# Scores by head halves on the two 64-row tiles of TensorE, and the loops over batches and experts written out

## The chip, the cores and the metric

The kernel runs on one core of a Trainium2 chip. The metric is the device time of one execution in microseconds (us); lower is better.

## The reference, cut to what matters

A cross-attention with 16 heads of 16 channels is followed by a mixture of 32 experts, each token going to its best two.

```python
B, S, SK, D, H, E, K, F = 64, 256, 77, 256, 16, 32, 2, 1024
q = split_heads(layernorm(x) @ wq + bq)          # 16 heads of 16 channels
k, v = split_heads(ctx @ wk + bk), split_heads(ctx @ wv + bv)
logits = einsum('bhqd,bhkd->bhqk', q, k) / sqrt(16) + (1 - mask) * -1e9
attn = softmax(logits) * group_prob
x = x + einsum('bhqk,bhkd->bhqd', attn, v) @ wo + bo
...
probs = softmax(layernorm(x) @ gate_w + gate_b)  # top 2 of 32 experts, capacity 1229 rows each
he = gelu(xe @ w1[e] + b1[e]);  ye = he @ w2[e] + b2[e]
x = x + sum over the two experts of weight * ye
```

## The kernel before, in words

Every operand of a product is split into two float16 parts, high and low, and a product is made of three TensorE matmuls (high by high, high by low, low by high) that add up in one PSUM bank: the helper `three`, lines 726 to 728.

**Attention stage.** One step per batch of 256 query rows, in a software pipeline: in one step TensorE (PE) works on the keys and queries of batch s, the scores and probabilities of s-1, the output projection of s-3, the gate of s-4. The order within a step is written out by hand for each engine (`one_step`), and engines meet only by semaphores. A batch has four units: two tiles of 128 queries by two halves c of the channels, each half with 8 heads. For a unit, `scores` (lines 739 to 757) makes 616 columns (8 heads by 77 keys) in two PSUM banks of 308 columns, `ps_s[:, 0]` for heads 0 to 3 and `ps_s[:, 1]` for heads 4 to 7. The 128 channels of the half are the contracted rows. To keep the heads apart, the keys lie in `kblk` as a block-diagonal matrix: head h has its 16 rows and its 77 columns, all else is zero, so for a bank 64 of the 128 rows meet zeros only. `kblk` is filled by eight DMAs per batch, issued by SyncE (SP) from `kc` (line 380), each after DVE has written the low part of the keys (line 1124). Each bank gets three products with `kblk` and two that add the mask (line 755): ten matmuls of 308 columns for a unit, 512 for each of the three products over the whole kernel. Bank n waits until ACT has finished the exponentials of the same bank of the unit before (`exp_done`, 2u-1+n). Then DVE takes the least of each head (line 1000), ACT makes eight exponentials (line 549), four per bank, POOL multiplies by the group probabilities (line 434), PE transposes them (line 767, `ps_t`), ACT copies them, PE multiplies them by v (line 782, `ps_v`), DVE normalises. POOL also scatters each row of the batch five steps back into an expert's table in memory by indirect DMAs (line 442); the waits for that batch's indices (lines 454 to 459) stand ahead of `group_probs(b, -1)`.

Steps 0 to 7 and 62 to 70 are written out; steps 8 to 61 are a hardware loop (`Fori`) of two steps on every engine. In steps 0 to 6 ACT's queue also fills the expert table (20 DMAs).

**Expert stage.** SP waits until all rows are in the table, then for each expert loads `words` (line 399) and, by one transposing DMA of 1280 rows, `xT` (line 401), the rows with channels on partitions. From the second expert on this waits until all of the up products of the expert before are done. PE makes the up products in three groups of 512, 512 and 205 rows (lines 910 to 922) and the down products of ten row tiles (lines 924 to 940); the wait for `xT` stands ahead of group 0. Experts 0, 1, 30 and 31 are written out on most engines, the others are a hardware loop of two.

Of the kernel before, what the change touches and what calls it, by code (L numbers as in the profile page):

```python
# [30 lines left out]
P = 128  # L31
# [22 lines left out]
MASK_HI, MASK_LO = 30512.0, 5.578125  # L54
GROUPS = [(0, 512), (512, 512), (1024, CAP - 1024)]
UNITS = TT * DC
B_V, B_O, B_G, B_Q, B_K, BW = 0, D, 2 * D, 2 * D + E, 3 * D + E, 4 * D + E
# [57 lines left out]
def moe_kernel(nc, io):  # L115
    ctx = ExitStack()
    with ctx:
# [57 lines left out]
        kc = sb("kc", [P, DC, 2, SK], F16)  # L175
        kblk = sb("kblk", [P, 2, DC, 2, UW], F16)
        q_hi = sb("q_hi", [P, 2, DC, S], F16)
# [97 lines left out]
        w1h_done, w1l_done, w2h_done, w2l_done = sem("w1h_done"), sem("w1l_done"), sem("w2h_done"), sem("w2l_done")  # L275
        xT_loaded, toki_done = sem("xT_loaded"), sem("toki_done")
        ew_done, eww_done, b2x_done, b1e_done = sem("ew_done"), sem("eww_done"), sem("b2x_done"), sem("b1e_done")
# [23 lines left out]
        def steps(eng, one_step):  # L301

            for s in range(FIRST):
                one_step(Batch(s // 2, s % 2))
            with eng.Fori(FIRST // 2, LAST // 2) as pair:
                for odd in range(2):
                    one_step(Batch(pair, odd))
            for s in range(LAST, LAST + LAG):
                one_step(Batch(s // 2, s % 2))
# [19 lines left out]
        def _(sp):  # L329
# [24 lines left out]
            def one_step(s):  # L354
# [20 lines left out]
                if s.exists():  # L375
                    sp.wait_ge(k_lo_done, s.n + 1)
                    if after(UNITS * (s.n - 1)):
                        sp.wait_ge(s_done, UNITS * (s.n - 1))
                    for h in range(HC):
                        sp.dma_start(kblk[DH * h:DH * h + DH, s.par, :, :, SK * h:SK * h + SK],  # L380
                                     kc[DH * h:DH * h + DH, :, :, :]).then_inc(k_spread[s.par], 16)
# [7 lines left out]

            def load_expert(e):  # L390
                if after(e):
                    sp.wait_ge(w1l_done, e)
                    sp.dma_start(w1st[:, :, :], w1_d[e]).then_inc(w1_loaded, 16)
                    sp.wait_ge(w2l_done, e)
                    sp.wait_ge(eww_done, e)
                    sp.dma_start(w2st[:, :, :], w2_d[e]).then_inc(w2_loaded, 16)
                    sp.dma_start(b2in[:, :], b2_d[e]).then_inc(b2_loaded, 16)
                    sp.wait_ge(up_done, len(GROUPS) * FC * e)
                sp.dma_start(words[:, :, :], words_d[e][:, :, D:RW]).then_inc(words_loaded, 16)

                sp.dma_start_transpose(out=xT[:, :, :], in_=rows_d[e][:, 0:2 * D]).then_inc(xT_loaded, 16)

            load_expert(0)
            load_expert(1)
            with sp.Fori(2, E) as e:
                load_expert(e)
            for i in range(NY):
# [4 lines left out]
        def _(pool):  # L412
# [33 lines left out]
            def one_step(s):  # L446
                a, b, c, d, e = s, s.back(1), s.back(3), s.back(4), s.back(5)

                if e.exists():
                    if e.fixed and e.n < FIRST - 5:  # L450

                        for n in range(e.n, e.n + 1 if e.n < FIRST - 6 else NST // 2):
                            pool.wait_ge(filled[n], 16 * (FILL_PARTS + n // (NST // 2 - 1)))
                    pool.wait_ge(idx_done, e.n + 1)
                    pool.wait_ge(first_done, e.n + 1)
                    pool.wait_ge(edl_done, e.n + 1)
                    pool.wait_ge(row_hi_done, e.n + 1)
                    pool.wait_ge(row_lo_done, e.n + 1)
                    pool.wait_ge(tok_done, e.n + 1)
                group_probs(b, -1)  # L460
                if e.exists():
# [64 lines left out]

            one_expert(0, 0)
            one_expert(1, 1)
            with pool.Fori(1, E // 2) as pair:
                for par in range(2):  # L530
                    one_expert(2 * pair + par, par)


        @block.scalar
        def _(act):
# [176 lines left out]
            high_w2(0, 0)  # L712
            one_expert(0, 0, True)
            one_expert(1, 1, True)
            with act.Fori(1, E // 2 - 1) as pair:
                for par in range(2):
                    one_expert(2 * pair + par, par, True)
            one_expert(E - 2, 0, True)
            one_expert(E - 1, 1, False)


        @block.tensor
        def _(pe):
# [15 lines left out]
            def scores(b, j):  # L739
                u = unit(b, j)  # L740
                t, c = j // DC, j % DC
                if j == 0:
                    pe.wait_ge(k_spread[b.par], 16 * HC * (b.pair + 1))
                    pe.wait_ge(q_lo_done, b.n + 1)
                    pe.wait_ge(neg_done, b.n + 1)
                qh, ql = (q[:, b.par, c, P * t:P * t + P] for q in (q_hi, q_lo))
                for n in range(2):
                    if after(u):
                        pe.wait_ge(exp_done, 2 * u - 1 + n)
                    o = ps_s[:, n, 0:HB * SK]  # L750
                    kh, kl = (kblk[:, b.par, c, m, HB * SK * n:HB * SK * (n + 1)] for m in range(2))
                    three(o, qh, ql, kh, kl, True, False)
                    for m in range(2):

                        ins = pe.matmul(o.rearrange("p (h k) -> p h k", h=HB), diag16[:, :],  # L755
                                        bcast(neg[:, b.par, m, t, :], 1, HB), start=False, stop=(m == 1))
# [153 lines left out]
            def up(e, par, g):  # L910
                s0, n = GROUPS[g]
                if g == 0:
                    pe.wait_ge(w1l_done, e + 1)
                    pe.wait_ge(xT_loaded, 16 * (e + 1))
                for f in range(FC):
# [34 lines left out]

            one_expert(0, 0)
            one_expert(1, 1)
            with pe.Fori(1, E // 2) as pair:
                for par in range(2):
                    one_expert(2 * pair + par, par)


        @block.vector
        def _(dve):
# [217 lines left out]
            def split_w1(e, par):  # L1177
                dve.wait_ge(w1h_done, e + 1)
                dve.scalar_tensor_tensor(w1_lo[:, par, :, :], w1st[:, :, :], WS, w1_hi[:, par, :, :], ALU.mult, ALU.subtract).then_inc(w1l_done, 1)
                dve.tensor_scalar(b1e[:, par, :], b1T[:, bass.ds(e, 1), :].rearrange("p a f -> p (a f)"), 1.0, None, ALU.mult).then_inc(b1e_done, 1)  # L1180

# [6 lines left out]
            def weights_of_rows(e, par):  # L1188
# [5 lines left out]
                dve.tensor_copy(toki[:, par, :], words[:, :, 0]).then_inc(toki_done, 1)  # L1194
                dve.tensor_scalar(ew[:, 0, :], words[:, :, 2], cst[:, bass.ds(e + C_E, 1)], 1.0 / WS, ALU.is_equal, ALU.mult)
                dve.tensor_scalar(ew[:, 1, :], words[:, :, 1], 1.0, None, ALU.add)
# [52 lines left out]
            weights_of_rows(0, 0)  # L1249
            one_expert(0, 0, True)  # L1250
            one_expert(1, 1, True)
            with dve.Fori(1, E // 2 - 1) as pair:
                for par in range(2):
                    one_expert(2 * pair + par, par, True)
            one_expert(E - 2, 0, True)
            one_expert(E - 1, 1, False)

# [22 lines left out]
```

## Time and profile before

| | us |
|---|---|
| median of 3 runs | 3039.71 (3039.12 to 3045.68) |
| the profiled execution's own time | 3040.76 |
| its span, first to last instruction | 3038.9 |
| granted TensorE clock, mean share | 0.983 |
| PE busy | 2914.1 (96%) |
| DVE, ACT, POOL busy | 2053.5, 1759.6, 1468.4 |
| DMA, mean | 98 GB/s |

PE's busy time is the union of matmuls whose ends are modelled, so neighbours overlap: how long one holds the engine is seen from the distance of two starts. In rows of time, the first number is the start in us from the span's start, the second the duration of all that the row merges; a bracket gives idle time before it and what ended that. Attention takes the span up to 1341 us, the experts the rest.

### The profile page before, as it was taken

The page shows a single profiled execution, that of the slowest core. Times are in us where ns is not written, and L with a number is a line of the kernel's source. Part 1 is how long each engine was busy: PE and PEld are TensorE (multiplying, and loading weights), DVE is VectorE, ACT ScalarE, POOL GpSimd, SP SyncE. Part 2 cuts the span into 40 slices and gives each one's busy share as a digit, 9 for nine tenths or more (in the row PEclk, how much of TensorE's full clock was granted, in tenths as well). Part 3 has the DMA queues.
Part 4 walks back from the last instruction along what each step waited for, and adds up shares of the span by engine and source line. Part 5 has one row for each costly group of instructions (what it writes and reads, how often), then busy time and mean ns, then how long its engine had stood idle before and what let it go on. Part 6 is the DMA issues. An engine that isn't in the chain of part 4 may idle for free.

```text
span 3038.9 us, 78659 instructions
## 1 busy us (share of the span) xinstructions
PE 2914.1 (96%) x26306; PEld 2316.1 (76%) x26306; DVE 2053.5 (68%) x5399; ACT 1759.6 (58%) x4355; POOL 1468.4 (48%) x1867
## 2 busy tenths in 40 slices
PE   5789999999999999959999999999999999999998
PEld 4678988988988898846767676777767676767676
DVE  4568888888888888746565666666565756566664
ACT  3578888888888888844444444444444444444443
POOL 2356666666666666643424343343434243433333
PEclk8899999999999999979999999999999999999999
DMA  7862222222222222223535344353535353444433
GB/s 277 280 222 86 86 86 85 78 79 81 80 78 72 73 70 76 70 85 65 112 80 105 85 87 103 72 118 69 121 66 118 69 107 83 100 90 82 108 70 44
DMA packets 427426, 297.72 MB, mean 98 GB/s; under 512 B 265814, under 2 KB 366456, under 8 KB 427364
## 3 DMA queue, kind: packets, MB, share of 16 engines
q1 hardware_dynamic: 347412, 186.07, 23.3%
q0 software_dynamic: 57856, 67.12, 12.7%
q10 hardware_dynamic: 22096, 43.75, 4.0%
q8 instruction: 33, 0.54, 0.1%
q14 instruction: 29, 0.24, 0.0%
HBM read 122.24 MB, written 134.74 MB: 85 GB/s over the span
## 4 chain that ended last, share of the span: by engine, by line
PE 84%; issue 4%; DVE 4%; POOL 2%; SPq 2%; DMA 2%; ACT 1%; POOLq 0%; ACTq 0%; DVEq 0%
PE ps_s L726 10%; PE ps_s L728 10%; PE ps_s L727 10%; PE ps_v L782 6%; PE ps_t L728 5%; PE ps_t L727 5%; PE ps_t L726 5%; PE ps_s L755 5%; PE ps_t L767 4%; PE ps_v L727 2%; PE ps_v L726 2%; PE ps_v L728 2%; SPq L380 2%; PE ps_c L726 2%; PE ps_c L727 2%
## 5 line engine op out<-in xcount | busy, mean ns | idle before, releaser
L673 ACT ACTIVATE sb_g<-ps_s,sb_b1e 128x512 f32<-128x512 f32 (+1 forms) x768 | 458.4, 601 | 364.4 <-PE ps_s L728 359.4
L514 POOL TENSOR_TENSOR sb_spare<-sb_spare 1x1 f32<-1x1 f32 x320 | 178.7, 558 | 982.2 <-ACT sb_y L683 982.2
L549 ACT ACTIVATE sb_ex<-ps_s,sb_mn 128x77 f32<-128x77 f32 x2048 | 467.6, 340 | 168.0 <-DVE sb_mn L1000 168.0
L726 PE MATMUL ps_s<-sb_xT,sb_w_hi 128*128 128x512 f16 (+1 forms) x1536 | 519.8, 338 | 29.5 <-DMA sb_xT<-slot_table 19.0
L515 POOL DMA_INDIRECT out_x<-sb_y,sb_toki x320 | 500.6, 1564 | 60.8 <-issue 60.8
L727 PE MATMUL ps_s<-sb_xT,sb_w_hi 128*128 128x512 f16 (+1 forms) x1536 | 518.1, 337 | 0.0
L728 PE MATMUL ps_s<-sb_xT,sb_w_lo 128*128 128x512 f16 (+1 forms) x1536 | 518.1, 337 | 0.0
L683 ACT ACTIVATE sb_y<-sb_z,sb_eww 128x256 f32<-128x256 f32 x320 | 162.4, 508 | 590.0 <-DVE sb_z L1223 590.0
L1212 DVE TENSOR_TENSOR sb_h_lo<-sb_g,sb_h_hi 128x512 f16<-128x512 f32 (+1 forms) x768 | 450.6, 587 | 26.4
L434 POOL TENSOR_TENSOR sb_pg<-sb_ex,sb_gp 128x616 f32<-128x616 f32 x256 | 355.2, 1388 | 191.7 <-DVE sb_idx L1172 144.9
L727 PE MATMUL ps_t<-sb_w_lo,sb_h_hi 128*128 128x256 f16 x1536 | 418.7, 273 | 0.0
L728 PE MATMUL ps_t<-sb_w_hi,sb_h_lo 128*128 128x256 f16 x1536 | 418.7, 273 | 0.0
L726 PE MATMUL ps_t<-sb_w_hi,sb_h_hi 128*128 128x256 f16 x1536 | 418.7, 273 | 0.0
L1210 DVE CAST sb_h_hi<-sb_g 128x512 f16<-128x512 f32 (+1 forms) x768 | 292.6, 381 | 151.2 <-ACT sb_g L673 97.2
L1000 DVE TENSOR_REDUCE sb_mn<-ps_s 128x8 f32<-128x616 f32 x256 | 204.7, 799 | 213.7 <-PE ps_s L755 212.5
L782 PEld LDWEIGHTS ps_v<-sb_v,sb_pT 128*128 128x128 f32 x2560 | 315.0, 194 | 8.3 <-issue 0.6
L782 PE MATMUL ps_v<-sb_v,sb_pT 128*128 128x48 f32 x2560 | 319.2, 272 | 0.5 <-DVE sb_att L1031 0.5
L442 POOL DMA_INDIRECT slot_table<-sb_rows,sb_idx x256 | 262.1, 1024 | 70.6 <-issue 62.3
L726 PEld LDWEIGHTS ps_s<-sb_xT,sb_w_hi 128*128 128x128 f16 x1536 | 150.2, 98 | 176.4 <-ACT sb_g L673 31.5
L1223 DVE TENSOR_TENSOR sb_z<-ps_t,sb_b2x 128x256 f32<-128x256 f32 x192 | 81.5, 424 | 286.7 <-PE ps_t L728 286.7
L728 PEld LDWEIGHTS ps_s<-sb_xT,sb_w_lo 128*128 128x128 f16 x1536 | 150.5, 98 | 121.4 <-issue 1.1
L562 ACT ACTIVATE sb_pT<-ps_t 128x640 f32<-128x640 f32 x256 | 184.5, 721 | 98.4 <-PE ps_t L767 98.4
(175 smaller groups left out, 7054.3 us busy)
## 6 DMA issues: line engine op xcount, KB each, us to landing
slot_table<-sb_h_lo ACTq DMA_DIRECT2D x20, 2072.0 KB, 9.0
sb_w1st<-in_w SPq DMA_DIRECT2D x32, 1024.0 KB, 5.6
sb_w2st<-in_w SPq DMA_DIRECT2D x32, 1024.0 KB, 5.9
sb_xin<-in_x SPq DMA_DIRECT2D x64, 256.0 KB
sb_res<-in_x SPq DMA_DIRECT2D x64, 256.0 KB, 3.1
out_x<-sb_x SPq DMA_DIRECT2D x64, 256.0 KB, 2.1
sb_kblk<-sb_kc SPq DMA_DIRECT2D x512, 9.6 KB, 1.9
out_x<-sb_y,sb_toki POOLq DMA_INDIRECT x320, 4.2
```

Of the source, the lines that this page charges most:

```text
L434: pool.tensor_tensor(pg[:, j % 2, 0:UW].rearrange("p (h k) -> p h k", h=HC), ex[:, j % 2, :].rearrange("p (h k) -> p h k", h=HC), bcast(gp ...
L442: pool.indirect_dma_start(table, bass.IndirectOffsetOnAxis(idx[:, e.par, n:n + 1], 0), rows[:, e.par, t, :], None, bounds_check=last_row, ...
L515: pool.indirect_dma_start(out, bass.IndirectOffsetOnAxis(toki[0:n, par, j:j + 1], 0), y[0:n, i, :], None, compute_op=ALU.add).then_inc(add ...
L549: ins = act.activation(ex[:, j % 2, SK * h:SK * h + SK], ps_s[:, h // HB, SK * (h % HB):SK * (h % HB) + SK], ACT.Exp, bias=mn[:, j % 2, h: ...
L673: act.activation(g32[:, f % 2, 0:n], up_bank(f)[:, 0:n], ACT.Gelu, bias=b1e[:, par, f:f + 1], scale=1.0 / WS).then_inc(gelu_done, 1)
L726: pe.matmul(o, a_hi, b_hi, start=first, stop=False)
L727: pe.matmul(o, a_hi, b_lo, start=False, stop=False)
L728: return pe.matmul(o, a_lo, b_hi, start=False, stop=last)
L782: ins = pe.matmul(o, pT[:, j % 2, P * n:P * n + P], v32[:, bb.par, n, c, :], start=(n == 0), stop=(n == NJ - 1), skip_group_check=True)
L1000: dve.tensor_reduce(mn[:, j % 2, :].rearrange("p (n h) -> p n h", n=2), ps_s[:, :, 0:HB * SK].rearrange("p n (h k) -> p n h k", h=HB), AX. ...
L1210: dve.tensor_copy(h_hi[:, g % 2, f, 0:n], g32[:, f % 2, 0:n]).then_inc(h_hi_done, 1)
L1212: dve.tensor_tensor(h_lo[:, g % 2, f, 0:n], g32[:, f % 2, 0:n], h_hi[:, g % 2, f, 0:n], ALU.subtract).then_inc(h_lo_done, 1)
```

## The change

- `kblk` keeps only 308 columns: heads 0 to 3 in rows 0 to 63, heads 4 to 7 in rows 64 to 127, each at column 77 (h mod 4). The same eight DMAs fill it.
- A score product contracts 64 rows only. Its three products are issued in turn for bank 0 (rows 0 to 63) and bank 1 (rows 64 to 127); the mask products follow, over 128 rows as before. The number of matmuls is the same, ten per unit. All of them now wait for both halves of the exponentials of the unit before.
- On POOL, `group_probs(b, -1)` stands ahead of the waits for the batch five steps back.
- `xT` comes by three transposing DMAs of 512, 512 and 256 rows, with a semaphore each; each waits for the up products of its own group of the expert before. `words` no longer waits for the up products. For expert 0 the first group's rows go ahead of `words`.
- All hardware loops are written out, and addresses by register become constants.

```diff
-        kblk = sb("kblk", [P, 2, DC, 2, UW], F16)
+        kblk = sb("kblk", [P, 2, DC, 2, HB * SK], F16)
...
         def steps(eng, one_step):
 
-            for s in range(FIRST):
-                one_step(Batch(s // 2, s % 2))
-            with eng.Fori(FIRST // 2, LAST // 2) as pair:
-                for odd in range(2):
-                    one_step(Batch(pair, odd))
-            for s in range(LAST, LAST + LAG):
+            for s in range(LAST + LAG):
                 one_step(Batch(s // 2, s % 2))
...
-                        sp.dma_start(kblk[DH * h:DH * h + DH, s.par, :, :, SK * h:SK * h + SK],
+                        sp.dma_start(kblk[DH * h:DH * h + DH, s.par, :, :, SK * (h % HB):SK * (h % HB) + SK],
                                      kc[DH * h:DH * h + DH, :, :, :]).then_inc(k_spread[s.par], 16)
...
-            def load_expert(e):
+            def load_rows(e, g):
+                s0, n = ROW_GROUPS[g]
                 if after(e):
-                    sp.wait_ge(w1l_done, e)
-                    sp.dma_start(w1st[:, :, :], w1_d[e]).then_inc(w1_loaded, 16)
-                    sp.wait_ge(w2l_done, e)
-                    sp.wait_ge(eww_done, e)
-                    sp.dma_start(w2st[:, :, :], w2_d[e]).then_inc(w2_loaded, 16)
-                    sp.dma_start(b2in[:, :], b2_d[e]).then_inc(b2_loaded, 16)
-                    sp.wait_ge(up_done, len(GROUPS) * FC * e)
-                sp.dma_start(words[:, :, :], words_d[e][:, :, D:RW]).then_inc(words_loaded, 16)
-
-                sp.dma_start_transpose(out=xT[:, :, :], in_=rows_d[e][:, 0:2 * D]).then_inc(xT_loaded, 16)
+                    sp.wait_ge(up_done, (len(GROUPS) * (e - 1) + g + 1) * FC)
+                sp.dma_start_transpose(out=xT[:, :, s0:s0 + n], in_=rows_d[e][s0:s0 + n, 0:2 * D]).then_inc(xT_loaded[g], 16)
+
+            for e in range(E):
+                if e == 0:
+                    load_rows(0, 0)
+                    sp.dma_start(words[:, :, :], words_d[0][:, :, D:RW]).then_inc(words_loaded, 16)
+                    load_rows(0, 1)
+                    load_rows(0, 2)
+                    continue
+                sp.wait_ge(w1l_done, e)
+                sp.dma_start(w1st[:, :, :], w1_d[e]).then_inc(w1_loaded, 16)
+                sp.wait_ge(w2l_done, e)
+                sp.wait_ge(eww_done, e)
+                sp.dma_start(w2st[:, :, :], w2_d[e]).then_inc(w2_loaded, 16)
+                sp.dma_start(b2in[:, :], b2_d[e]).then_inc(b2_loaded, 16)
+                sp.dma_start(words[:, :, :], words_d[e][:, :, D:RW]).then_inc(words_loaded, 16)
+                for g in range(len(GROUPS)):
+                    load_rows(e, g)
...
+                group_probs(b, -1)
                 if e.exists():
...
-                group_probs(b, -1)
                 if e.exists():
                     scatter(e, 0)
...
-                qh, ql = (q[:, b.par, c, P * t:P * t + P] for q in (q_hi, q_lo))
+                if after(u):
+                    pe.wait_ge(exp_done, 2 * u)
+                products = [(q_hi, 0), (q_hi, 1), (q_lo, 0)]
+                for i in range(3):
+                    q, m = products[i]
+                    for n in range(2):
+                        rows_n = slice(HB * DH * n, HB * DH * (n + 1))
+                        pe.matmul(ps_s[:, n, 0:HB * SK], q[rows_n, b.par, c, P * t:P * t + P], kblk[rows_n, b.par, c, m, :],
+                                  start=(i == 0), stop=False)
                 for n in range(2):
-                    if after(u):
-                        pe.wait_ge(exp_done, 2 * u - 1 + n)
-                    o = ps_s[:, n, 0:HB * SK]
-                    kh, kl = (kblk[:, b.par, c, m, HB * SK * n:HB * SK * (n + 1)] for m in range(2))
-                    three(o, qh, ql, kh, kl, True, False)
                     for m in range(2):
-
-                        ins = pe.matmul(o.rearrange("p (h k) -> p h k", h=HB), diag16[:, :],
+                        ins = pe.matmul(ps_s[:, n, 0:HB * SK].rearrange("p (h k) -> p h k", h=HB), diag16[:, :],
                                         bcast(neg[:, b.par, m, t, :], 1, HB), start=False, stop=(m == 1))
...
-                    pe.wait_ge(xT_loaded, 16 * (e + 1))
+                pe.wait_ge(xT_loaded[g], 16 * (e + 1))
```

## Rows read from the trace of the kernel before

**Rows 1.** The page: PE's busy time, and the chain that ended last, by engine.

```profile
PE 2914.1 (96%) x26306; PEld 2316.1 (76%) x26306; DVE 2053.5 (68%) x5399; ACT 1759.6 (58%) x4355; POOL 1468.4 (48%) x1867
...
PE 84%; issue 4%; DVE 4%; POOL 2%; SPq 2%; DMA 2%; ACT 1%; POOLq 0%; ACTq 0%; DVEq 0%
```

**Rows 2.** Busy time of engines in two stretches: two attention steps, and the experts.

```profile
600.00:638.65 38.65, 38.25 (x441) 34.77 (x438) 31.09 (x98) 31.95 (x101) 25.76 (x39) 1.00 0.28 79
...
1400.00:3000.00 1600.00, 1590.21 (x11775) 1137.26 (x11774) 1003.93 (x2151) 703.10 (x1103) 612.55 (x612) 1.00 0.45 92
```

**Rows 3.** Groups of instructions: the first score product, with PE's idle time before it.

```profile
L726 PE MATMUL ps_s<-sb_kblk,sb_q_hi 128*128 128x308 f16 x512 | 152.6, 298 | 37.8 <-DMA sb_kblk<-sb_kc 36.9 <-ACT sb_ex L549 0.6 <-issue 0.2
```

**Rows 4.** Timeline of PE in one attention step, 603 to 618 us.

```profile
603.78 0.29 PE L726 MATMUL ps_s<-sb_kblk,sb_q_hi 128*128 128x308 f16 x1
...
604.46 0.29 PE L726 MATMUL ps_s<-sb_kblk,sb_q_hi 128*128 128x308 f16 x1
...
605.13 1.21 PE L782 MATMUL ps_v<-sb_v,sb_pT 128*128 128x48 f32 x10
...
607.13 0.71 PE L767 MATMUL ps_t<-sb_cst,sb_pg 128*128 128x128 f32 x5
607.68 0.29 PE L726 MATMUL ps_s<-sb_kblk,sb_q_hi 128*128 128x308 f16 x1
...
612.11 0.29 PE L726 MATMUL ps_s<-sb_kblk,sb_q_hi 128*128 128x308 f16 x1
...
613.43 0.18 PE L869 MATMUL ps_c<-sb_picks,sb_ones 128*128 128x32 f16 x1
...
615.17 0.63 PE L880 MATMUL ps_b<-sb_cst,sb_att 128*128 128x128 f32 x4 [0.20 <-DVE sb_q_lo L1144]
...
618.13 0.29 PE L726 MATMUL ps_s<-sb_kblk,sb_q_hi 128*128 128x308 f16 x1
```

**Rows 5.** Timeline of DVE and ACT in the same step.

```profile
605.33 0.80 DVE L1000 TENSOR_REDUCE sb_mn<-ps_s 128x8 f32<-128x616 f32 x1 [0.66 <-PE ps_s L755]
...
606.16 1.83 ACT L549 ACTIVATE sb_ex<-ps_s,sb_mn 128x77 f32<-128x77 f32 x8 [0.42 <-DVE sb_mn L1000]
...
608.58 0.69 DVE L1112 TENSOR_TENSOR sb_xnT_lo<-ps_b,sb_xnT_hi 128x512 f16<-128x512 f32 x1 [0.74 <-ACT sb_xnT_hi L622]
...
610.77 0.28 DVE L1124 SCALAR_TENSOR_TENSOR sb_kc<-ps_a,sb_kc 128x154 f16<-128x154 f32 x1
```

**Rows 6.** SP's timeline in this step; kblk DMAs' landing times, 400 to 1200 us.

```profile
611.08 5.11 SPq L380 DMA_DIRECT2D sb_kblk<-sb_kc  x8
...
DMA to landing us min/median/max: 1.8/1.9/1.9
```

**Rows 7.** Step 62, written out: PE's wait, landings; instruction queue, 1255:1345 and whole span.

```profile
  PE ps_s L726: 0.6, 1
...
DMA to landing us min/median/max: 1.8/1.9/3.2
...
q8 instruction: 6, 0.10, 0.5%
...
q8 instruction: 33, 0.54, 0.1%
```

**Rows 8.** SP's timeline in step 3, among the table's fill.

```profile
99.16 10.49 SPq L380 DMA_DIRECT2D sb_kblk<-sb_kc  x8
```

**Rows 9.** Start of the experts (timeline), and POOL's wait (waits of the whole span).

```profile
1352.40 0.39 SPq L399 DMA_DIRECT2D sb_words<-slot_table  x1
1352.84 5.34 SPq L401 DMA_TRANSPOSE sb_xT<-slot_table  x1
...
1360.40 0.59 PE L726 MATMUL ps_s<-sb_xT,sb_w_hi 128*128 128x512 f16 x1 [19.03 <-DMA sb_xT<-slot_table]
...
POOL sb_pg L434 <- DVE sb_idx L1172: 144.9, 59, 2.7
```

**Rows 10.** Waits between 1400 and 3000 us: the only one of PE.

```profile
PE ps_s L726 <- ACT sb_g L673: 9.6, 30, 0.3
```

More of the change, by code:

```diff
@@ L55 @@
 GROUPS = [(0, 512), (512, 512), (1024, CAP - 1024)]
+ROW_GROUPS = [(0, 512), (512, 512), (1024, ROWS - 1024)]
 UNITS = TT * DC
@@ L275, in moe_kernel @@
         w1h_done, w1l_done, w2h_done, w2l_done = sem("w1h_done"), sem("w1l_done"), sem("w2h_done"), sem("w2l_done")
-        xT_loaded, toki_done = sem("xT_loaded"), sem("toki_done")
+        xT_loaded, toki_done = [sem(f"xT_loaded{g}") for g in range(len(GROUPS))], sem("toki_done")
         ew_done, eww_done, b2x_done, b1e_done = sem("ew_done"), sem("eww_done"), sem("b2x_done"), sem("b1e_done")
@@ L388, in _ @@
                 sp.wait_ge(x1_stored[par], 16 * NB // 2)
-            def load_expert(e):
+            def load_rows(e, g):
+                s0, n = ROW_GROUPS[g]
                 if after(e):
-                    sp.wait_ge(w1l_done, e)
-                    sp.dma_start(w1st[:, :, :], w1_d[e]).then_inc(w1_loaded, 16)
-                    sp.wait_ge(w2l_done, e)
-                    sp.wait_ge(eww_done, e)
-                    sp.dma_start(w2st[:, :, :], w2_d[e]).then_inc(w2_loaded, 16)
-                    sp.dma_start(b2in[:, :], b2_d[e]).then_inc(b2_loaded, 16)
-                    sp.wait_ge(up_done, len(GROUPS) * FC * e)
-                sp.dma_start(words[:, :, :], words_d[e][:, :, D:RW]).then_inc(words_loaded, 16)
-                sp.dma_start_transpose(out=xT[:, :, :], in_=rows_d[e][:, 0:2 * D]).then_inc(xT_loaded, 16)
[L403 to L406, printed above, removed]
+                    sp.wait_ge(up_done, (len(GROUPS) * (e - 1) + g + 1) * FC)
[13 more added lines that the diff above has]
+                sp.dma_start(b2in[:, :], b2_d[e]).then_inc(b2_loaded, 16)
+                sp.dma_start(words[:, :, :], words_d[e][:, :, D:RW]).then_inc(words_loaded, 16)
+                for g in range(len(GROUPS)):
+                    load_rows(e, g)
             for i in range(NY):
@@ L525, in one_expert @@
                     add_tile(e, par, j)
[L527 to L531, printed above, removed]
+            for e in range(E):
+                one_expert(e, e % 2)
         @block.scalar
@@ L712, in _ @@
             high_w2(0, 0)
[L713 to L719, printed above, removed]
+            for e in range(E):
+                one_expert(e, e % 2, e + 1 < E)
         @block.tensor
@@ L949, in one_expert @@
                     down(e, par, j)
[L951 to L955, printed above, removed]
+            for e in range(E):
+                one_expert(e, e % 2)
         @block.vector
@@ L1179, in split_w1 @@
                 dve.scalar_tensor_tensor(w1_lo[:, par, :, :], w1st[:, :, :], WS, w1_hi[:, par, :, :], ALU.mult, ALU.subtract).then_inc(w1l_done, 1)
-                dve.tensor_scalar(b1e[:, par, :], b1T[:, bass.ds(e, 1), :].rearrange("p a f -> p (a f)"), 1.0, None, ALU.mult).then_inc(b1e_done, 1)
+                dve.tensor_scalar(b1e[:, par, :], b1T[:, e, :], 1.0, None, ALU.mult).then_inc(b1e_done, 1)
             def split_w2(e, par):
@@ L1194, in weights_of_rows @@
                 dve.tensor_copy(toki[:, par, :], words[:, :, 0]).then_inc(toki_done, 1)
-                dve.tensor_scalar(ew[:, 0, :], words[:, :, 2], cst[:, bass.ds(e + C_E, 1)], 1.0 / WS, ALU.is_equal, ALU.mult)
+                dve.tensor_scalar(ew[:, 0, :], words[:, :, 2], cst[:, C_E + e:C_E + e + 1], 1.0 / WS, ALU.is_equal, ALU.mult)
                 dve.tensor_scalar(ew[:, 1, :], words[:, :, 1], 1.0, None, ALU.add)
@@ L1249, in _ @@
             weights_of_rows(0, 0)
[L1250 to L1256, printed above, removed]
+            for e in range(E):
+                one_expert(e, e % 2, e + 1 < E)
 NAMES = {"x": "x", "ctx": "ctx_1024", "gp": "fside_BxSxS2_0", "mask": "mask_BxSxS2_ik1",
```

## The prediction

> **What bounds the kernel now.** I read the page first: PE is busy for 96% of the span and holds 84% of the chain that ended last [rows 1]. As ends of matmuls are modelled, I then looked at two stretches: in two attention steps PE is busy for 38.25 of 38.65 us, in the experts for 1590 of 1600, while ACT and DVE stand at 32 and 31 of 38.65 [rows 2]. So both stages are PE's, and a matmul taken off it is time, until the next chain of waits closes. The timeline shows what a matmul costs. A bank's five products of 308 columns take from 603.78 to 604.46, and the unit's ten until 605.13: 1.35 us, 0.131 to 0.135 each, though each row says 0.29 [rows 4]. The distance between starts is the price; the 0.16 beyond it is a tail that the next matmul covers. A step lasts 19.32 us (half of 38.65).
>
> **The score products.** The change keeps ten matmuls a unit, but two 64-row products of different banks can run side by side. If they do, six slots become three: 3 x 0.131 = 0.39 us a unit, and the block is 0.92 instead of 1.31. Four units would give 1.57 us a step. Not all of that is had; I follow the step from block to block, counting from the start of the first.
> - Block 0 to block 1: only PE's work lies between, and the exponentials end in time (0.92 + 0.2 to DVE + 0.80 + 0.03 + 1.83 = 3.78, and PE comes some 4.6 after the start). Gain 0.39.
> - Block 1 to block 2: today it takes from the end of block 1, 605.13, to 607.68, that is 2.55 us of PE's work. The loop through DVE and ACT takes longer: least from 605.33, exponentials from 606.16 for 1.83, so 607.99 [rows 4, 5], about 0.06 more to PE. Today block 2's first bank asks only for half of them, so nothing waits; now both banks wait for all: 608.05 less 607.68 is a stall of 0.37. Gain 0.39 - 0.37, say 0.04 with rounding.
> - Block 2 to block 3: today 607.68 to 612.11. DVE's work on the queries (608.58 + 0.69 = 609.27) is ready when the least of block 2 is wanted, so the exponentials of unit 2 end 2.9 us after the block, and PE has 3.1 us of work. Gain 0.39.
> - Block 3 to the next block 0: from 613.43 (end) to 618.13. PE's wait of 0.20 for `q_lo`, behind the least of block 3 on DVE, stays as it is [rows 4]. Gain 0.39.
>
> Together 1.22 us: the step would be 18.10.
>
> **A second chain, the DMAs of `kblk`.** The low part of the keys is ready at 610.77 + 0.28 = 611.05. SP issues eight DMAs in 5.11 us, and the last lands 1.9 us after its own issue, about 1.25 after the end of the eight: 617.44, while PE comes at 618.13 [rows 4 to 6]. The slack is 0.64 us. Between `kc` and that block PE loses 0.39 (block 3) and no more, so 0.2 to 0.3 us is left. It is enough while landings take 1.9.
>
> **Loops written out.** For PE's own work this costs nothing: the experts of either form run at the same rate, with no wait but 30 of 0.3 us for ACT [rows 10]. But written-out code is fetched: the instruction queue shows 6 transfers in 90 us of such code against 33 in the whole span. In step 62, the first written out again, the last `kblk` DMA lands 3.2 us after its issue, and PE waits 0.6 [rows 7]; in the loop from 400 to 1200 us no landing passes 1.9 [rows 6]. I read this as a fetch ahead of it on a DMA engine, at 1.3 us. Fetches at about 13 us, and a window of some 1.5 us where one hurts, give one step in four or three; a hit costs up to 1.3 less the slack. I take 0.2 us a step as a mean; bounds 0 (never) and 1.15 (always: 17.9 + 1.35 = 19.25 a step).
>
> **Changing between 64 and 128 rows.** Each unit goes from 128-row products to 64-row products and back: 8 changes a step. No row shows one. The lower bound is 0: where PE goes from float32 transposes to float16 products (607.13 to 607.68 for five, 0.11 each) nothing is lost [rows 4]; a gain is excluded, as a change adds no work that could be saved. The upper bound is the tail that a neighbour no longer covers plus a weight load of 0.10 that nothing hides: 0.29 - 0.13 + 0.10 = 0.26. I take 0.04, near the row of the other kind of change, the only one there is: 0.32 us a step. "TensorEngine Tiling (Array Packing)" of the Trainium skill, section "Tiling Modes", says that changing the tiling mode, not just the tile, drains the engine. No row here can show it; by it the price would lie at the tail, 0.16, or above, which is the second rival below.
>
> **Steps and the sum.** Steps 8 to 63: 19.32 becomes 18.10 + 0.32 + 0.20 = 18.62, 0.70 x 56 = 39 us. Steps 0 to 6 are bound by `kblk` (9 to 11 us for eight issues, among the fill of the table [rows 8], and 36.9 us of waiting [rows 3]); only the way from block 0 to `kc` gets shorter, by three blocks less the stall, 0.80, less six changes: 0.56 x 7 = 4 us.
>
> **`xT` in three parts.** At the start PE waits 19.03 us for one transposing DMA of 1280 rows: issued from 1352.84 for 5.34, landed 2.1 later [rows 9]. With 512 rows first, ahead of `words`, issue starts at 1352.40, ends after 0.4 x 5.34 = 2.14, lands at 1356.7: 3.6 us gained. After that nothing: PE has no wait for `xT` [rows 10], so the earlier transposes save waits of SP only; they are the same bytes, and the later `words` of expert 0 are wanted only when the first gelu is done.
>
> **POOL's reordering.** POOL loses 144.9 us in 59 waits, 2.5 each, for the indices before `group_probs(b, -1)` [rows 9]. PE wants that product some 4 us later, behind block 0, proj and gate, so I count 0; its cover is that distance. The two indirect DMAs that are passed come at most 0.4 us later, and only SP at the end of the stage waits for such.
>
> Sum: 39 + 4 + 3.6 = 47. The profiled execution took 3040.76, so 2994; the median of the runs is 1.05 lower, so 2993.
>
> **The rivals.**
> 1. *Nothing lost.* A change of rows costs 0 and fetches rarely hit: 18.10 to 18.30 a step, 57 to 68 us, with 5.6 and 3.6: 2962 to 2973. For it: PE hides its other changes. Chance 0.25.
> 2. *The change of rows is dear (slower).* PE must empty and load anew before and after each block of 64-row products. At 0.26 the step is 18.10 + 2.08 = 20.18, 0.86 x 56 = 48 lost, 0.77 x 7 = 5 lost, 3.6 gained: 3090. It decides from 77.5 / (8 x 56 + 6 x 7) = 0.158 us a change. At 0.16, the tail alone, nothing is left: 3042. That rival is for the slower side at 0.12, for no change at 0.09.
> 3. *The pairs run one behind the other*, so the change doesn't do what it says: the block stays 1.31, block 2 waits 0.37, +21 us, less 3.6: 3057. Against it: they share neither rows nor bank. Chance 0.09. "TensorE: Matmul & The Clock Gate" of the skill, Part 3, has row tiles starting about 4 ns apart; no row here shows a pair.
> 4. *`kblk` takes over.* Each step is hit by a fetch: 19.25, 0.07 x 56 = 4, with 5 and 3.6: 3028. For it: the one step shown of written-out code away from the fill was hit [rows 7]. Chance 0.10.
>
> **How the numbers follow.** The forecast has 0.35 (2980 to 3015), rival 1 0.25, rival 4 0.10: faster 0.70. No change (within 0.2%, 6 us, about what a measurement of this kernel can tell) 0.09. Slower: 0.12 + 0.09 = 0.21. For 8 in 10 the range goes from rival 1's lower end (2962, and 4 for a rounding of 0.07 a step: 2958) to the even case with as much above it, 3045; rivals 2's dear end and 3 stay out.
>
> **What would show it.** In the changed kernel's timeline: two L-lines of 64-row products starting within some 10 ns and pairs 0.13 us apart; a block of 0.92 us or little more, where every excess is the change of rows; a wait of PE of 0.4 us before block 2 for the exponentials; starts of block 0 at 18.6 us; waits of PE for `kblk` in some steps, next to instruction transfers; the first `xT` wait 15.4 instead of 19.0. The prediction is wrong if the block stays at 1.3 us, if waits for `kblk` come every step, or if experts no longer follow each other at PE's rate.

## The result, and the profile after

The changed kernel takes 3024.45 us (median of 4 runs, 3022.55 to 3025.95) against 3040.96 for the kernel before beside it: a ratio of 0.9945, interval [0.9933, 0.9957]. It is faster by 16.5 us. The forecast had the direction, and its range (2958 to 3045) holds the time, but it wanted 47 us: the gain is about a third of that.

The page of the kernel after: span, busy time, PE's clock by fortieths, the instruction queues, and the chain by engine [rows 1].

```profile
span 3024.2 us, 71858 instructions
PE 2878.1 (95%) x26306; PEld 2212.0 (73%) x26306; DVE 2052.7 (68%) x5399; ACT 1764.0 (58%) x4355; POOL 1465.4 (48%) x1867
PEclk8789999999999999979999999999999999999999
q8 instruction: 210, 3.44, 0.5%
q14 instruction: 140, 1.15, 0.1%
PE 79%; DVE 5%; SPq 5%; ACT 4%; issue 3%; DMA 3%; POOL 0%; ACTq 0%; DVEq 0%; POOLq 0%
```

PE still bounds the kernel, but its part of the chain fell from 84% to 79%. The instruction queue q8 carries 210 transfers, where it carried 33 [rows 7].

PE's timeline in a step after; compare [rows 4].

```profile
602.34 0.74 PE L762 MATMUL ps_t<-sb_cst,sb_pg 128*128 128x128 f32 x5
603.01 0.44 PE L746 MATMUL ps_s<-sb_kblk,sb_q_hi 64*128 64x308 f16 x4
603.29 0.29 PE L746 MATMUL ps_s<-sb_kblk,sb_q_lo 64*128 64x308 f16 x2
603.51 0.72 PE L750 MATMUL ps_s<-sb_neg,sb_diag 128*128 128x308 f16 x4
604.08 1.21 PE L777 MATMUL ps_v<-sb_v,sb_pT 128*128 128x48 f32 x10
...
606.09 0.71 PE L762 MATMUL ps_t<-sb_cst,sb_pg 128*128 128x128 f32 x5
607.00 0.44 PE L746 MATMUL ps_s<-sb_kblk,sb_q_hi 64*128 64x308 f16 x4 [0.21 <-ACT sb_ex L547]
...
611.26 0.44 PE L746 MATMUL ps_s<-sb_kblk,sb_q_hi 64*128 64x308 f16 x4
...
612.30 0.18 PE L864 MATMUL ps_c<-sb_picks,sb_ones 128*128 128x32 f16 x1
...
614.05 0.63 PE L875 MATMUL ps_b<-sb_cst,sb_att 128*128 128x128 f32 x4 [0.20 <-DVE sb_q_lo L1136]
...
617.43 0.44 PE L746 MATMUL ps_s<-sb_kblk,sb_q_hi 64*128 64x308 f16 x4 [0.27 <-DMA sb_kblk<-sb_kc]
```

The pairs run side by side. Four products with `q_hi` take from 603.01 to 603.29, two slots of 0.14; in the unmerged records the two of a pair start 3 ns apart. But 0.22 us lie between the start of the last pair (603.29) and that of the first mask product (603.51), where a slot is 0.13; and the first pair starts 0.20 after the last transpose (602.806 in the unmerged records), where 0.109 is usual. Each change of rows costs 0.09 to 0.10. The block is 1.07 us instead of 1.35 (block 1 of both), and not 0.92.

DVE and ACT in the same step; compare [rows 5].

```profile
604.28 0.80 DVE L992 TENSOR_REDUCE sb_mn<-ps_s 128x8 f32<-128x616 f32 x1 [0.56 <-PE ps_s L750]
...
605.11 1.84 ACT L547 ACTIVATE sb_ex<-ps_s,sb_mn 128x77 f32<-128x77 f32 x8 [0.32 <-DVE sb_mn L992]
```

The exponentials end at 606.95, and block 2 loads its first weights at 607.00: PE waits 0.21 for them. The wait that was forecast is there.

PE's waits from 214 to 1290 us after (total, times, longest), and in a second fence the landings of the `kblk` DMAs from 400 to 1200 us.

```profile
PEld ps_s L746 <- DMA sb_kblk<-sb_kc: 16.8, 28, 2.1
PE ps_s L746 <- ACT sb_ex L547: 11.8, 56, 0.2
PE ps_b L875 <- DVE sb_q_lo L1136: 11.0, 56, 0.2
PE ps_s L746 <- DMA sb_kblk<-sb_kc: 10.5, 19, 1.9
```
```profile
DMA to landing us min/median/max: 1.9/1.9/4.0
```

Landings reach 4.0 us, where none passed 1.9 [rows 6]. The records of single DMAs tie that to the fetches: in 18 of the 22 steps longer than 18.95 us a transfer of 8 or 16 KB of instructions starts between 1.5 us before the end of the eight issues and the block; where 16 KB start at that end (615.09, for 1.09 us, against an end at 615.21) the block is late, as at 617.43 above. In 11 of the 34 other steps one is there too, mostly of 8 KB and 0.4 us, or too late to hurt. One of the four long steps without a transfer was not long by `kblk` itself: behind PE's longest wait for it (1.89 us, up to 292.5) PE ran at 1.2 GHz from 294.7 to 298.1 (granted clock 0.50), and block 0 to block 1 took 1.6 us more. That the transfers and the late DMAs meet on one DMA engine is a reading; the records do not name the engine.

Step 6 (steps are numbered here by the batch whose scores they make, from its block 0 on) with its clock: the window of 192 to 214 us after and its first part alone, then that of 192.6 to 212 before. The granted clock is the first number behind the last bracket.

```profile
192.00:214.00 22.00, 21.54 (x219) 17.80 (x219) 15.49 (x49) 14.43 (x48) 10.84 (x18) 0.84 0.54 175
...
192.26:199.09 6.83, 6.83 (x37) 5.21 (x34) 3.33 (x9) 1.84 (x8) 2.50 (x6) 0.50 0.97 333
```
```profile
192.60:212.00 19.40, 19.20 (x220) 17.46 (x221) 14.97 (x49) 14.40 (x48) 11.28 (x18) 1.00 0.64 205
```

Both kernels come out of a wait for `kblk` at 192 us (2.6 us after, 2.8 before). Before, PE stayed at 2.4 GHz, and block 1 followed block 0 in 4.98 us. After, the clock fell to 1.2 GHz right behind the wait, from 192.3 to 199.1 us, and it took 8.04.

The start of the experts after; compare [rows 9].

```profile
1346.63 0.59 PE L719 MATMUL ps_s<-sb_xT,sb_w_hi 128*128 128x512 f16 x1 [15.97 <-DMA sb_xT<-slot_table]
```

**Where the time went**, between the two profiled spans (3038.9 and 3024.2, 14.7 apart): from block 0 of step 7 to that of step 63, 56 steps, it took 1084.0 us and takes 1071.5, 12.5 gained; the start of block 0 of step 7 is 2.3 later (211.91, 214.20); the wait for `xT` is 3.1 shorter; expert 0 is 0.9 shorter (54.57, 53.69) and the others the same (52.07 each); the last steps and the end give 0.5. Expert 0 varies by that much without the change: over all the traces below it takes 54.0 to 54.8 with one `xT` DMA and 53.7 to 54.8 with three.

### The profile page after: what moved, and what is told of

It is laid out like the page before. It is cut to its first block, busy times and chain, and to the rows that moved or that the text cites. A ratio compares the mean times of both kernels' runs of the same rounds, so it can differ in the third digit from the quotient of the medians.

```text
span 3024.2 us, 71858 instructions
## 1 busy us (share of the span) xinstructions
PE 2878.1 (95%) x26306; PEld 2212.0 (73%) x26306; DVE 2052.7 (68%) x5399; ACT 1764.0 (58%) x4355; POOL 1465.4 (48%) x1867
## 4 chain that ended last, share of the span: by engine, by line
PE 79%; DVE 5%; SPq 5%; ACT 4%; issue 3%; DMA 3%; POOL 0%; ACTq 0%; DVEq 0%; POOLq 0%
PE ps_s L719 9%; PE ps_s L721 8%; PE ps_s L720 8%; PE ps_t L721 6%; PE ps_t L719 6%; PE ps_t L720 6%; PE ps_s L750 5%; SPq L376 5%; PE ps_s L746 4%; PE ps_v L777 4%; ACT sb_ex L547 3%; DVE sb_mn L992 3%; PE ps_v L719 3%; PE ps_v L721 3%; PE ps_v L720 3%
## 5 line engine op out<-in xcount | busy, mean ns | idle before, releaser
L719 PEld LDWEIGHTS ps_s<-sb_xT,sb_w_hi 128*128 128x128 f16 x1536 | 149.9, 98 | 173.3 <-ACT sb_g L671 32.0
L720 PEld LDWEIGHTS ps_s<-sb_xT,sb_w_hi 128*128 128x128 f16 x1536 | 150.4, 98 | 118.1 <-issue 0.6
```

Source lines behind the costliest of these rows:

```text
L719: pe.matmul(o, a_hi, b_hi, start=first, stop=False)
L720: pe.matmul(o, a_hi, b_lo, start=False, stop=False)
```

## The experiments

Ratios are to the kernel before on the same chip (3039.9, 3040.7 and 3040.8 us in the three sets). Two figures of each trace carry most verdicts, and this table has them: the undisturbed attention step, and the time from block 0 of step 7 to that of step 63, with what it has beyond 56 such steps.

```
kernel        code         step    beyond   steps 7 to 63   median
before        loops       19.32      2.0       1084.0       3040.96
tile_only     loops       18.88      1.8       1059.2       3015.84
undo_tile     written out 19.32     14.1       1096.1       3049.32
after         written out 18.89     13.8       1071.5       3024.45
klo_after     written out 18.88      3.2       1060.7       3013.75
pool_undo     written out 18.88     12.4       1069.8       3022.35
xt_one        written out 18.89     11.9       1069.6       3025.55
masks_first   loops       18.78      2.1       1053.9       3009.89
best2         loops       18.78      0.6       1052.4       3005.37
```

### The products alone, and everything but the products

tile_only: the kernel before, its loops kept, with the products and the narrow `kblk`.

```diff
+                if after(u):
+                    pe.wait_ge(exp_done, 2 * u)
+                products = [(q_hi, 0), (q_hi, 1), (q_lo, 0)]
...
+                        pe.matmul(ps_s[:, n, 0:HB * SK], q[rows_n, b.par, c, P * t:P * t + P], kblk[rows_n, b.par, c, m, :],
+                                  start=(i == 0), stop=False)
```

> The kernel before with the 64-row score products and the narrow kblk alone; loops, xT and POOL's order as before. Theory A (a change between 64 and 128 rows costs 0.09 us, and the written-out loops cost about 13 us by instruction fetches that delay the kblk DMAs): steps of 18.89 us in the whole loop instead of 19.32, so 0.43 x 56 = 24 us less than before, with the start of the kernel uncertain by 3: about 3017, less than the changed kernel. Theory B (all that is missing of the gain lies in the changes of rows, and written-out loops are free): steps of 19.1 as the changed kernel has in the mean, about 3028.

undo_tile: the changed kernel with the old products and the wide `kblk`.

> The changed kernel with the score products of before (128 rows, wide kblk, a wait per bank); written-out loops, xT in three parts and POOL's order stay. Theory A: steps of 19.32 that no fetch hits and longer ones where a fetch comes before the last kblk DMA, 10 to 14 us in sum, less 3 for xT: 3047 to 3052, slower than before. Theory B: only xT's 3 us: 3038.

Measured: tile_only 3015.84 us, 0.9917 [0.99, 0.9934]; undo_tile 3049.32 us, 1.0027 [1.0018, 1.0037]. PE's waits for `kblk` from 214 to 1290 us, first of tile_only, then of undo_tile:

```profile
PE ps_s L753 <- DMA sb_kblk<-sb_kc: 1.5, 3, 0.9
```
```profile
PE ps_s L719 <- DMA sb_kblk<-sb_kc: 9.3, 17, 1.3
```

Theory A holds. Of the change only the products bring anything in the steps: 24.9 us with loops (1084.0 less 1059.2), 24.6 without (1096.1 less 1071.5), 0.44 a step. Writing the loops out costs 12.1 and 12.3 us there (1096.1 less 1084.0, 1071.5 less 1059.2). The steps where PE does not wait for `kblk` are equally long in either form but for one, so it is lateness of `kblk`, and in the changed kernel's profile 1.6 us of it the stretch at 1.2 GHz behind the longest such wait. The slack when nothing disturbs is 0.6 us, with the old products as with the new.

### `xT` in three parts, loops kept

xt_only: the kernel before with the three transposing DMAs, a semaphore each, and `words` ahead of them.

```diff
-                sp.dma_start_transpose(out=xT[:, :, :], in_=rows_d[e][:, 0:2 * D]).then_inc(xT_loaded, 16)
+                sp.dma_start_transpose(out=xT[:, :, s0:s0 + n], in_=rows_d[e][s0:s0 + n, 0:2 * D]).then_inc(xT_loaded[g], 16)
...
-                    pe.wait_ge(xT_loaded, 16 * (e + 1))
+                pe.wait_ge(xT_loaded[g], 16 * (e + 1))
```

> The kernel before with xT in three parts (and words no longer behind the up products) alone, loops kept. Both theories: the first wait for xT falls from 19.0 to about 16, nothing else moves: 3 to 4 us less than before, 3037.

Measured: 3112.42 us, 1.0234 [1.0217, 1.0251]: a miss of 75 us. Its attention is that of before (1083.4 for its 56 steps) and its first wait for `xT` 15.99. The experts lost it. Its timeline of PE at the start of one, the windows behind that start and of 1600 to 2900 us, and of the latter the instruction queue and PE's wait:

```profile
1572.08 0.61 PE L737 MATMUL ps_s<-sb_xT,sb_w_hi 128*128 128x512 f16 x1 [3.37 <-issue]
1572.47 0.63 PE L738 MATMUL ps_s<-sb_xT,sb_w_hi 128*128 128x512 f16 x1
1572.90 0.63 PE L739 MATMUL ps_s<-sb_xT,sb_w_lo 128*128 128x512 f16 x1
```
```profile
1572.00:1582.00 10.00, 9.93 (x33) 3.96 (x34) 4.20 (x8) 3.05 (x5) 0.00 (x0) 0.70 0.28 34
1600.00:2900.00 1300.00, 1251.77 (x9143) 886.52 (x9141) 771.20 (x1664) 542.90 (x855) 480.27 (x480) 0.98 0.46 90
```
```profile
q8 instruction: 108, 1.77, 0.5%
```
```profile
PE ps_s L737 <- issue: 40.4, 12, 3.5
```

PE's loop holds two experts, and each of the twelve rounds in this window begins with 3.4 us in which PE waits for nothing that the profile shows, and then products of 512 columns start 0.43 us apart for a while (1.2 GHz) where they start 0.21 apart otherwise. The kernel before fetched nothing in this stretch; this one fetches nine times a round. Two waits per expert, with the arithmetic of their values, were added to the loop on PE, nothing else there; SP's loop has the three DMAs as well, and written out (after, other experts 52.07) these cost nothing. I read this as a loop body that no longer stays in PE's instruction memory; no run shows that memory or its size. That the number of instructions does it, and not their place, wasn't tried apart.

### `xT` by one DMA again, and POOL's order

xt_one: the changed kernel with one transposing DMA per expert, behind `words`. pool_undo: the changed kernel with `group_probs(b, -1)` behind the waits again.

> The changed kernel with xT by one transposing DMA per expert again (all else kept, loops written out). Theory A (the three parts are worth only the earlier start of expert 0, 3.06 us of PE's wait there and 0.88 in expert 0 itself): 3024.4 + 3 to 4 = 3028, PE's first wait for xT 19.0 again, the other experts at 52.07. Rival: three DMAs instead of one also cost something in each of the 31 other experts, hidden so far, so that one DMA gives it back: 3024 or less.

> The changed kernel with POOL's group probabilities behind the waits for the batch five steps back again. Theory A (PE wants that product some 4 us later, so the order is worth nothing): 3024.4 within 3 us, no wait of PE for the group probabilities. Rival: with a step shorter by 0.43 us the old order would be late for PE, so the reordering is what keeps a step at 18.89: above 3030, a wait of PE for them in each step.

Measured: xt_one 3025.55 us, 0.9948 [0.9932, 0.9965]; pool_undo 3022.35 us, 0.9941 [0.9925, 0.9958]. In xt_one's profile PE waits 18.84 us for `xT` and expert 0 takes 54.77, 3.9 us more in all than after, and the other experts 52.07. That is the number of theory A, but only the wait, 2.9 us, is the three parts' doing: expert 0 takes 54.58 in pool_undo and 54.26 in undo_tile, which have the three parts too, so its 1.1 us is scatter. That the median is only 1.1 higher comes from attention, where this kernel reached step 7 1.3 us earlier and lost 1.9 less beyond the undisturbed steps, 1.6 of it the stretch at 1.2 GHz that it doesn't have. pool_undo has that luck too (2.3 and 1.4), has no wait of PE for the group probabilities, and its step is 18.88: the order on POOL is worth nothing that can be seen. As xt_one has the same attention as the changed kernel, 3 us of a profile can come from the place of the code or from the run alone; whether any part of pool_undo's is POOL's stays open.

### More slack for `kblk`

klo_after: the changed kernel, with the low part of the keys on DVE directly behind the least of unit 2, not behind the work on the queries.

```diff
                 if b.exists():
                     least(b, 2)
+                if a.exists():
+                    dve.wait_ge(k_hi_done, a.n + 1)
+                    dve.scalar_tensor_tensor(kc[:, :, 1, :], ...).then_inc(k_lo_done, 1)
```

> The changed kernel with DVE's low part of the keys moved up, from behind sums(1) and the second aggregation to just behind the least of unit 2, so that the eight kblk DMAs start some 0.8 us earlier. Theory A (the waits for kblk are the price of fetches, and 0.6 us of slack lets them through): with 1.4 us of slack most of the 13 us of such waits go, and the first seven steps, bound by kblk, get 0.8 us shorter each: about 3006 to 3010. Theory B (waits for kblk do not matter): 3019 to 3024.

Measured: 3013.75 us, 0.9911 [0.9894, 0.9927], 10.7 us below the changed kernel, but not the 3006 to 3010 of theory A: the first seven steps gave 1.5 us (block 0 of step 7 at 212.7 instead of 214.2), not 0.8 each. The eight DMAs start 0.8 us earlier in the step (11.09 us after block 0 instead of 11.92). PE's wait for them from 214 to 1290 us:

```profile
PE ps_s L746 <- DMA sb_kblk<-sb_kc: 1.7, 5, 0.5
```

The fetches are as many (75 of q8 between 400 and 1200 us, 74 in the changed kernel), but they hardly reach PE any more: 0.8 us of slack gives back 10.8 of the 12.3 us in the 56 steps. So the cost of the written-out code is that a DMA with little slack comes late, not the fetch as such.

### The price of a change of rows

six_changes: tile_only with the mask products between the pairs, so that a unit changes six times and not twice. The ten products are the same.

```diff
+                    if i < 2:
+                        for n in range(2):
+                            pe.matmul(ps_s[:, n, 0:HB * SK].rearrange("p (h k) -> p h k", h=HB), diag16[:, :],
+                                      bcast(neg[:, b.par, i, t, :], 1, HB), start=False, stop=False)
```

> On tile_only: the mask products stand between the pairs (pair, two masks, pair, two masks, pair), so that a unit has six changes between 64 and 128 rows instead of two; the same ten products. Theory A (0.09 us a change, on PE's path in every unit): 4 x 4 x 0.09 = 1.45 us a step more, steps of 20.3 and 93 us in all: about 3108. Theory D (the 0.09 is a price of the first product's weights only, hidden in between): under 3050.

Measured (one execution): 3111.55 us, a step of 20.55. A block in its timeline:

```profile
475.40 0.31 PE L753 MATMUL ps_s<-sb_kblk,sb_q_hi 64*128 64x308 f16 x2
475.64 0.44 PE L757 MATMUL ps_s<-sb_neg,sb_diag 128*128 128x308 f16 x2
476.01 0.31 PE L753 MATMUL ps_s<-sb_kblk,sb_q_hi 64*128 64x308 f16 x2
476.25 0.44 PE L757 MATMUL ps_s<-sb_neg,sb_diag 128*128 128x308 f16 x2
476.62 0.31 PE L753 MATMUL ps_s<-sb_kblk,sb_q_lo 64*128 64x308 f16 x2
476.86 0.19 PE L871 MATMUL ps_c<-sb_picks,sb_ones 128*128 128x32 f16 x1
```

From its first product to what follows it takes 1.46 us, where this block takes 1.06 in tile_only: four more changes, 0.10 each. This is the size read at the edges of a block, so it is the price of a change in general, not something of float32 next to float16. The step agrees (1.67 us for 16 more changes, 0.104 each), but by two things that cancel: three blocks now end in 64-row products ahead of float32 products, which costs 0.10 more (see masks_first), and PE's waits for the exponentials and for `q_lo` shrink by 0.2 and 0.1.

masks_first: tile_only with the four mask products first, those of bank 0 after half of the exponentials.

```diff
+                for n in range(2):
+                    if after(u):
+                        pe.wait_ge(exp_done, 2 * u - 1 + n)
+                    for m in range(2):
+                        pe.matmul(ps_s[:, n, 0:HB * SK]..., diag16[:, :], ..., start=(m == 0), stop=False)
```

> On tile_only (3015.8 us, steps of 18.88): the four mask products go ahead of the three pairs, those of bank 0 after the exponentials of bank 0 alone. Theory A (block 2 stands and waits for the exponentials, and each side of a block pays 0.09 for the change of rows whatever the order): up to two mask products, 0.26 us, are done during the wait, so a step is 18.63 to 18.70 and the time about 3003. Theory C (the wait at block 2 is not on the path, or the order of products changes their price): within 3 of tile_only.

Measured: 3009.89 us, 0.9897 [0.988, 0.9913], 6 us below tile_only, where theory A wanted 13 and the rival none. Of the step's two waits of 0.20 us the one for the exponentials is gone, and block 1 to block 2 takes 3.79 instead of 3.97. That for `q_lo` is only halved, to 0.09, too short for the list of waits: the transposes behind it still start 0.147 us after `q_lo` is ready. The other side is in its timeline:

```profile
608.79 0.69 PE L750 MATMUL ps_s<-sb_neg,sb_diag 128*128 128x308 f16 x4
609.42 0.44 PE L757 MATMUL ps_s<-sb_kblk,sb_q_hi 64*128 64x308 f16 x4
609.70 0.29 PE L757 MATMUL ps_s<-sb_kblk,sb_q_lo 64*128 64x308 f16 x2
609.92 1.32 PE L784 MATMUL ps_v<-sb_v,sb_pT 128*128 128x48 f32 x10
```

Its v products, behind the pairs now, take 1.32 us instead of 1.21: the second of them starts 0.15 behind the first, where 0.04 is usual. Three blocks are followed by v products and give back 0.09 each (0 and 2 take 4.89 and 4.36 us to the next, 4.81 and 4.27 in tile_only), and the step is 0.10 shorter. A change of rows costs more with float32 products behind it: behind block 3, where small float16 products follow, the second starts only 0.01 later than in tile_only.

### Not in turn

not_in_turn: tile_only, with the three products of bank 0 issued first, then the three of bank 1.

> On tile_only: the three products of bank 0, then the three of bank 1, instead of in turn. Theory A (two 64-row products overlap only when they are neighbours in the order of issue): five slots of 0.135 instead of three, 0.27 us a unit, steps of 19.9 to 20.0, about 3085. Rival (the queue brings products of the other rows forward on its own): as tile_only, 3016. Rival (rows never overlap at a change of bank): six slots, 3110.

Measured (one execution): 3017.22 us, a step of 18.91 against 18.88. A block in its timeline:

```profile
472.59 0.44 PE L753 MATMUL ps_s<-sb_kblk,sb_q_hi 64*128 64x308 f16 x4
472.86 0.30 PE L753 MATMUL ps_s<-sb_kblk,sb_q_lo 64*128 64x308 f16 x2
473.09 0.73 PE L757 MATMUL ps_s<-sb_neg,sb_diag 128*128 128x308 f16 x4
```

By the order of issue the first `q_lo` product is the third of six. Yet two slots pass before it, and 0.23 after it come the masks: the block has the form of the one with pairs. Unmerged, the products of the two halves start 9 to 11 ns apart, three times. So the products of bank 1 start ahead of earlier ones of bank 0; issuing in turn is not what makes the pairs. The order of issue is that of the kernel's text; the records do not show it by themselves.

### What beats both kernels

best2: loops kept, with tile_only, masks_first and klo_after together, and `xT` in three parts for expert 0 alone, in code that is written out on PE anyway, on semaphores of its own.

```diff
+                if not after(e):
+                    pe.wait_ge(xT_first[g], 16)
...
+            load_first()
-            load_expert(0)
```

> The kernel before with its loops kept, and with: the 64-row products and the narrow kblk, mask products first, the low part of the keys moved up on DVE, and xT in three parts for expert 0 alone, on semaphores of its own, so that the loop of PE gets no instruction more. Theory A: masks_first (about 3003) less 5 for the first seven steps less 3 for xT: 2995, better than both kernels. Rival (the chain through DVE gets longer by the low part moved up): above masks_first.

Measured: 3005.37 us, 0.9882 [0.9866, 0.9899]: 19 us below the changed kernel and 35.4 below the one before beside it. I expected 10 us more of a gain. It gains 4.5 on masks_first: 3 us of the shorter wait (15.6), 1.5 in the 56 steps, where the loops had little lateness to take away, and 1.3 in the first seven, where 5 were expected, less 0.7 by the scatter of expert 0. Its step is 18.78 as there.

## Why the prediction was right or wrong

**What bounds the kernel: right.** PE's matmuls set the step, and what was taken off PE became time until the loop through DVE and ACT closed.

**The pairs: right.** They start 3 ns apart, as "TensorE: Matmul & The Clock Gate" of the Trainium skill, Part 3, has it (about 4 ns). Six slots became three (of 0.14 us). Rival 3 is out: it wanted 3057.

**The change of rows: the step that failed.** "I take 0.04, near the row of the other kind of change, the only one there is." Read from the timeline it is 0.09 (0.20 - 0.109 and 0.22 - 0.131), from six_changes 0.10, so eight changes a step take 0.7 to 0.8 us and not 0.32. The nearest row was of another kind: between float32 transposes and float16 products all 128 rows stay in use. With 0.09 in place of 0.04, the ways from blocks 0, 2 and 3 to the next each gain 0.39 - 0.18 - 0.02 (for slots of 0.14) = 0.19, measured 0.17 to 0.18. The Trainium skill's "TensorEngine Tiling (Array Packing)", "Tiling Modes", says that changing the mode drains the engine; the trace agrees that a change costs, at 0.09 less than the tail of 0.16 that I took as its price. The prediction put the price that decides the sign at 0.158, but left its own 11 us of fetches out of that; with them it is (77.5 - 11.2) / 490 = 0.135. The 0.09 is on the fast side of either, by less than it seemed.

**Block 1 to block 2: mechanism right, size wrong.** I had the gain eaten by the wait, 0.04 left, and charged the changes on top in the same way as elsewhere. The chain is block, least, exponentials, and a block longer by 0.15 than forecast (1.07, not 0.92) goes into it in full: 3.98 us, 0.10 longer than before (3.88). Together the undisturbed step is 18.89, where 18.10 + 0.32 = 18.42 was forecast: 0.47 x 56 = 26 us, the larger part of the 32 between the 47 forecast and the 14.7 of the two profiles.

**`kblk` and the fetches: right in kind and nearly in size.** Forecast 0.2 us a step, 11 us; measured 13.8 / 56 = 0.25, in 22 of 56 steps, more than "one step in four or three". The fetches are denser than "about 13 us" (which itself is not what the row says: six in 90 us are one in 15): 74 on q8 in 800 us, one in 11. The slack of 0.2 to 0.3 was wrong: from the start of the eight issues to block 0 it is 18.89 - 11.92 = 6.97 us, 7.05 before, so 0.6 is left. What made up for it are more hits and longer ones, up to 4.0 us from issue to landing, where I went by 3.2. As 1.8 of the 13.8 are there with loops, 12 come of the written-out code, 1.6 of them by the stretch at 1.2 GHz, which I had not thought of. So near a size is in part luck: too much slack taken off, too few hits counted. "For PE's own work this costs nothing" was right, and rival 4, a hit in each step, is out.

**The first steps: wrong.** 4 us forecast, 2.3 lost. Up to block 0 of step 6 0.5 us is gained (192.05 against 192.57), and kernels with the same work there differ by 2.2 (189.8 in pool_undo). Then the clock falls behind PE's wait for `kblk`. The three kernels with the old products (before, undo_tile, xt_only) keep it, with 4.97 or 4.98 us from block 0 to block 1, and reach step 7 at 211.9 to 212.8 us. Eight kernels with the new ones lose it for 6.8 us, with 7.85 to 8.08 us there, and reach step 7 at 211.9 to 214.2. Only six_changes has new products and keeps the clock: its wait is 1.8 us, where the eight have 2.3 to 3.0; but the three with old products keep it after 2.7 to 2.8. So the wait alone does not decide it, and why it falls in one kernel and not in the other wasn't tried apart and stays open. The prediction has no term for the clock.

**`xT`: right.** 3.6 forecast, 3.1 measured; xt_one gives back 2.9. That it needs written-out code, or to be kept to expert 0, I had not seen. **POOL's order: right,** nothing.

So the 14.7 us are 24.6 from the products, 3.1 from `xT`, 0.9 of scatter in expert 0 and 0.5 at the end, less 12.1 for the code written out and 2.3 at the first steps. Some 40% of the gain went to a part of the change that brings nothing in the steps.

## What to carry to other kernels

Splitting a product over row tiles saves slots but pays about 0.1 us for each change of the number of rows: count the changes first, group the products of one kind, and look at what now waits behind the block. Before loops are written out, ask for the slack of each small DMA that PE waits for, since code then travels by DMA as well; and when something is added to a loop whose body is long, look in the trace for idle time of the kind "issue" at the head of its rounds. Where the only row for a price is of another kind, it says little: the middle of the bounds, 0.13, was as near to the 0.09 measured as the 0.04 taken, and would have shown that the whole gain hung on this price.

## What the runs showed of the hardware that was not expected

- Products on different halves of the rows overtake each other: bank 1's first starts 9 to 11 ns behind bank 0's first although two others were issued between (3017.22 against 3015.84 us).
- A change between 64 and 128 rows costs 0.09 to 0.10 us, and with float32 products behind it about 0.2 (0.09 before the first of them, 0.10 before the second).
- Two more waits per expert in PE's loop took 72 us (3112.42 against 3039.9): 3.4 us at the head of each round, and 1.2 GHz behind it, 0.43 us a product instead of 0.21. That the length of the loop is the cause is a reading, not shown.
- A transfer of 16 KB of instructions takes 0.9 to 1.7 us (median 1.05 of 210), and DMAs of 9.6 KB land up to 2.1 us late beside such (4.0 instead of 1.9).
- PE's clock fell to 1.2 GHz behind a wait of 1.9 us (294.7 to 298.1 in the changed kernel) and behind one of 2.6 us, and stayed at 2.4 GHz behind one of 2.8 us in the kernel before.
